# Three groups of 128x2048 products moved from VectorE to GpSimd in a two-layer kernel

## The diff under test

Three groups of elementwise products are issued by GpSimd (`blk.gpsimd`) in place of VectorE (`blk.vector`), each of eight instructions of 128x2048 for each of the two sequences: `tf = xnT * rsb` (bf16 inputs, f32 output), and the product `s * g` at the start of the closing block of layer 0 and of layer 1 (all bf16, in place). The first group waits for `asc` of the piece before, which frees `tf`; VectorE's compare and subtract stay where they were. The other two groups wait for semaphores of the block before and, in layer 1, for the load of `g`.

```diff
                             for jj in range(8):
-                                xj = xnT[:, jj * 2048:(jj + 1) * 2048]
-                                inc(v.tensor_mul(tf[:], xj, rsb[:]), "az")
                                 v.wait_ge(sems["asc"], BB["asc"] + 2 * (jj + 1))
                                 v.tensor_tensor(gtb[:], ti, tf2[:], ALU.is_gt)
                                 inc(v.tensor_sub(aqT[:, jj * 2048:(jj + 1) * 2048],
...
+                        @blk.gpsimd
+                        def _(g):
+                            g = DW(g)
+                            g.wait_ge(sems["tc"], BB["tc"])
+                            g.wait_ge(sems["bc"], BB["bc"] + 32)
+                            g.wait_ge(sems["asc"], BB["asc"])
+                            for jj in range(8):
+                                if jj >= 1:
+                                    g.wait_ge(sems["asc"], BB["asc"] + 2 * jj)
+                                inc(g.tensor_mul(tf[:],
+                                                 xnT[:, jj * 2048:(jj + 1) * 2048],
+                                                 rsb[:]), "az")
...
+                        @blk.gpsimd
+                        def _(g):
+                            g = DW(g)
+                            for jj in range(8):
+                                g.wait_ge(sems["sl"], BB["sl"] - 8 + jj + 1)
+                                g.wait_ge(sems["gs"], BB["gs"] - 7 + jj)
+                                sl_ = xnT[:, jj * 2048:(jj + 1) * 2048]
+                                inc(g.tensor_mul(sl_, sl_,
+                                                 gT[:, jj * 2048:(jj + 1) * 2048]), "sg")
+
                         @blk.vector
                         def _(v):
                             v = DW(v)
-                            for jj in range(8):
-                                sl_ = xnT[:, jj * 2048:(jj + 1) * 2048]
-                                inc(v.tensor_mul(sl_, sl_,
-                                                 gT[:, jj * 2048:(jj + 1) * 2048]), "sg")
...
+                            @blk.gpsimd
+                            def _(g):
+                                g = DW(g)
+                                g.wait_ge(sems["dg"], BB["dg"] + 16)
+                                for jj in range(8):
+                                    g.wait_ge(sems["we"],
+                                              BB["we"] - 32 + 4 * (jj + 1))
+                                    seg = xnt1[:, jj * S:(jj + 1) * S]
+                                    inc(g.tensor_mul(seg, seg,
+                                                     qT[:, jj * S:(jj + 1) * S]),
+                                        "sg")
+
                             @blk.vector
                             def _(v):
                                 v = DW(v)
-                                v.wait_ge(sems["dg"], BB["dg"] + 16)
-                                for jj in range(8):
-                                    seg = xnt1[:, jj * S:(jj + 1) * S]
-                                    inc(v.tensor_mul(seg, seg, qT[:, jj * S:(jj + 1) * S]),
-                                        "sg")
```

## The computation

```python
# x: (16, 2048, 1024); every step is by token, but the recurrence and the attention
# --- layer 0 ---
xn = layernorm(x)
s = silu(ema_convolution(xn) + xn * omega)          # a two-term recurrence along s
a_scale = max(|xn|, axis=-1) + 1e-8
a_quant = round(clip(xn / a_scale * 127, -128, 127))
g = silu((a_quant @ w_quant.T) * (w_scale * a_scale / 127))
x = x + s * g                                        # product by element
# --- layer 1 ---
xn = layernorm(x)
s = causal_attention(xn)                             # 16 heads of 64, RoPE
g = silu(xn + 0.5 * ffn(layernorm(xn)))              # 1024 -> 4096 -> 1024
x = x + s * g                                        # product by element
```

## Where the time went without the edit

| what | us |
|---|---|
| device time, median of 3 (lowest, highest) | 5317.58 (5314.56, 5320.71) |
| the profiled execution's own time | 5342.33 |
| its span, slowest core | 5340.8 |
| TensorE matmul busy | 2856.2 (53%) |
| VectorE busy | 1794.6 (34%) |
| ScalarE busy | 1240.8 (23%) |
| GpSimd busy, DMA issues and four small memsets alone | 82.5 (2%) |
| mean granted TensorE clock, of full speed | 0.688 |

### Its profile

How to read it: one execution, slowest core, us unless ns; L and a number is a source line. 1 busy time by engine, 2 the same in 40 slices (tenths; PEclk the granted TensorE clock), 3 DMA queues, 4 the chain that set the end, 5 groups by cost and what they waited for, 6 DMA issues and landing times. The chain is left out here.

```text
span 5340.8 us, 38006 instructions; the slowest of 8 cores (5299.2 to 5340.8 us)
## 1 busy us (share of the span) xinstructions
PE 2856.2 (53%) x10487; PEld 1053.2 (20%) x10628; DVE 1794.6 (34%) x2806; ACT 1240.8 (23%) x1641; POOL 82.5 (2%) x130
## 2 busy tenths in 40 slices
PE   1104111131027888777756777766453677776644
PEld 0001110020013333333322211111121221111112
DVE  5586555854321011111137201012335710101233
ACT  1222332132011222222200044433100014443310
POOL 0000000000110000000000000000000000000000
PEclk9977555565557898888889955555577985555556
DMA  1100420025840000000022100000034200000004
GB/s 57 40 0 16 124 81 0 0 81 159 196 107 16 16 3 14 16 16 16 16 61 20 18 0 1 0 1 1 16 111 103 34 0 1 1 0 1 1 16 158
DMA packets 124473, 203.21 MB, mean 38 GB/s; under 512 B 73248, under 2 KB 81440, under 8 KB 122224
## 3 DMA queue, kind: packets, MB, share of 16 engines
q1 hardware_dynamic: 72848, 124.22, 7.2%
q0 software_dynamic: 51424, 76.55, 7.0%
HBM read 183.71 MB, written 50.33 MB: 44 GB/s over the span
## 5 line engine op out<-in xcount | busy, mean ns | idle before, releaser
L1468 PE MATMUL P<-A,A 128*68 128x512 bf16 (+14 forms) x1280 | 603.0, 554 | 402.0 <-DVE A L108 304.2
L108 ACT ACTIVATE A<-P 128x1024 bf16<-128x1024 f32 (+7 forms) x768 | 594.7, 774 | 866.5 <-PE P L1441 834.3
L1124 PE MATMUL P<-A,w1sb 128*128 128x512 bf16 x2006 | 478.1, 401 | 155.6 <-ACT A L108 153.0
L108 DVE TENSOR_TENSOR A<-A,sb 128x128 bf16<-128x128 bf16 x512 | 115.3, 225 | 1294.0 <-ACT A L108 1291.0
L1441 PE MATMUL P<-A,A 64*128 64x512 bf16 (+3 forms) x1280 | 530.7, 557 | 29.1 <-PEq L1426 25.4
L1137 PE MATMUL P<-A,w2sb 128*128 128x512 bf16 x2006 | 452.9, 386 | 10.4 <-ACT A L108 8.0
L108 DVE TENSOR_TENSOR A<-A,A 128x512 bf16<-128x512 bf16 (+4 forms) x464 | 345.5, 747 | 175.0 <-ACT A L108 78.3
L108 ACT ACT_TABLE_LOAD x23 | 29.5, 1283 | 1502.2 <-PE P L1441 945.2
L108 DVE SCALAR_TENSOR_TENSOR A<-P,A 128x512 f32<-128x512 f32 x64 | 44.3, 692 | 916.9 <-PE P L1137 916.9
L108 ACT ACTIVATE A<-A,sb 128x512 bf16<-128x512 f32 (+2 forms) x208 | 209.6, 1008 | 596.2 <-DVE A L108 562.6
L820 PE MATMUL P<-A,wqT 128*128 128x512 bf16 x500 | 117.9, 397 | 414.0 <-DVE A L108 413.5
(11 more groups left out here) (77 smaller groups left out, 1974.5 us busy)
## 6 DMA issues: line engine op xcount, KB each, us to landing
A<-x SPq DMA_DIRECT2D x64, 512.0 KB, 4.3
x1sc<-A SPq DMA_DIRECT2D x32, 512.0 KB, 5.6
scb<-fc1s POOLq DMA_DIRECT2D x8, 2048.0 KB, 14.2
scb<-fc2s POOLq DMA_DIRECT2D x32, 512.0 KB, 5.6
A<-x1sc SPq DMA_DIRECT2D x32, 512.0 KB, 5.5
out<-A SPq DMA_DIRECT2D x32, 512.0 KB, 3.7
xn1sc<-A SPq DMA_DIRECT2D x32, 256.0 KB, 2.8
w1sb<-fc1q POOLq DMA_DIRECT2D x8, 1024.0 KB, 20.1
```

The costliest lines, as they stand in the source:

```text
L108: res = f(*a, **k)
L1124: last = t.matmul(pf[ft % 4][:, 0:TCW], w1sb[:, jj * F_FFN + ft * 128: jj * F_FFN + (ft + 1) * 128], hsl[:, jj * TCW:(jj + 1) * TCW], star ...
L1468: last = t.matmul(pso[li][0:65 + i_, pa:pa + pl], vext[:, kt * TROW + VROW * h: kt * TROW + VROW * h + 65 + i_], ptb[:, base + pa - c["q0r ...
```

## Measured

The edit cost 2.1% of the run time.

| what | before | after |
|---|---|---|
| device time, median (lowest, highest), us | 5315.44 (5312.61, 5550.81) | 5428.06 (5420.93, 5628.12) |
| executions | 10 | 10 |
| ratio, 95% interval | | 1.0207 (1.0195 to 1.0218) |
| span of the profiled execution, slowest core, us | 5340.8 | 5427.4 |
| VectorE busy, us | 1794.6 | 1771.5 |

The kernel became slower by 5315.44 x 0.0207 = 110 us (104 to 116).

A forecast was written before the change was run, and what follows sets the result against it. The prediction took a serial chain, not an engine's total, to bound the kernel where the change acts. With the lock, 5318 + 102 (closing blocks) + 36 (loop) gave about 5455; it predicted 5450 us, range 5385 to 5485.

The forecast's parts named there:

- What bounds the kernel there: Quantising loop and closing blocks: a serial chain bounds, not an engine's total; turn 11.16 us, TensorE idle 10.44 us in layer 0.
- the closing blocks: Closing blocks: 32 products, each 1.30 us on VectorE, now 4.5, plus 102 us, all ahead of TensorE's transposes.
- The price of a product: All three moved groups: every product on GpSimd takes 4.5 us, bf16 ones too; VectorE takes 2.29 with f32 output.
- The loop: Quantising loop: GpSimd's product of the next piece meets VectorE's compare and subtract; plus 36 us if locked, 28 returned if overlapped.
- the two engines exclude each other: Quantising loop: a turn carries 4.66 + 4.5 where it had 6.86, plus 2.3; adds 36 us; two chances in three.
- a true overlap: Quantising loop, rival: a turn falls by 2.3 us, returning 28 us, time 5392; chance is what the lock's two in three leaves.
- A faster kernel: Moved products: GpSimd at VectorE's 1.30 us (bf16) and 2.29 (f32) beside VectorE; only loop overlap counts, 5290 us; faster 0.03.

## Looking back

### Why the prediction was right, and which of its terms were too large

**What bounds the kernel there: right.** The prediction said that the quantising loop and the closing blocks are serial chains, so that a dearer instruction shows in the end in full. In both closing blocks of a sequence (they multiply `s * g` and transpose it back) TensorE waits for the eighth product: from the first product to the first transpose it took 10.6 to 10.9 us before and 33.6 after, with no other engine at work. VectorE's busy time fell by 23 us and the kernel became 110 us slower (ratio 1.0207, 1.0195 to 1.0218).

**The main cause.** `s * g` on GpSimd takes 4.04 us a piece and 0.16 to the next one, against 1.31 us on VectorE, and all 32 of them are on the path: 32 x (4.20 - 1.31) = 93 us. With these two groups alone moved, the kernel took 1.0167 (1.0147 to 1.0187) of the time before, 89 us: four fifths of the whole.

**The price of a product: direction right, size missed.** The prediction took 4.5 us for each, reasoning that an engine that fetches its two operands in turn needs twice VectorE's 2.29; how GpSimd fetches its operands, no run here shows. It measured 4.04, and 4.20 with the gap. So the closing blocks were put at 102 us where 93 were due. The Trainium skill, GPSIMD Engine Reference, section 3.1, has 4497 ns for an addition of 2048 fp32 elements; with bf16 inputs, and f32 or bf16 output alike, this trace has 4044 ns, and the measurement decides.

**The loop: mechanism right, size missed.** In the quantising loop VectorE compares and subtracts one piece while GpSimd multiplies the next. Two chances in three went to the case that the two engines exclude each other while both read two inputs from SBUF; the rest went to a true overlap, which would have made each turn of the loop shorter. The exclusion is what happened. Compare (2.29 us), product (4.04) and subtract (2.29) run one behind the other in 8.34 us; VectorE's subtract shows 5.98 us because it is held until GpSimd's product ends, and GpSimd's product shows 6.1 us because it was held by the compare. A turn went from 11.16 to 12.59 us. When compare and subtract took their second operand from PSUM (which leaves out the rounding correction), with the same starts, they kept 2.28 us each, the product 4.07, and the turn fell to 8.72 us. The Trainium skill, SBUF — State Buffer, section "Who interferes with whom", says that a VectorE instruction with two SBUF inputs contends with a GpSimd instruction that reads SBUF, over a shared pair of ports that is an exclusive lock; the trace agrees, 5.98 us for an instruction of 2.29. The term was put at plus 36 us and was 23 by the trace (2 x 11.4); with the loop alone moved the kernel took 1.0039 (1.0002 to 1.0075) of the time before. The prediction counted 4.66 + 4.5 = 9.16 us for the three operations of a turn, and they took 8.34: 0.46 of the difference is the product's price, and the rest, 0.36, is that the second and the third each begin their work 0.14 us before the one ahead ends, and that the gap of 0.08 us between compare and subtract is gone. That the 0.14 us is start-up work which needs no operand is likely and not shown.

**The other side.** A faster kernel needed GpSimd to keep VectorE's pace and run beside it. Neither holds: the all-bf16 product costs 3.3 times as much there (4.04 us against 1.22), and the two engines exclude each other. Nor does a smaller share help: with two of the eight products on GpSimd and six on VectorE at once, the eight took 15.15 us where VectorE alone took 10.44, and the kernel took 1.0075 (1.0042 to 1.0109) of the time before, of which these blocks account for 19 us.

**The sum.** By the trace of one core, closing blocks 2 x (23.0 + 22.7) and loops 2 x 11.4 make 114 us; 110 were measured (104 to 116). The prediction's terms were 102 and 36, 138 us, against 91 and 23 in this trace: the loop's term was 13 us too high and that of the closing blocks 11. That the 5450 is only 22 us off the measured 5428 owes 5 us to its being set below its own sum of 5455.

### What to carry to other kernels

Before an instruction is moved to an idle engine, ask whether the old engine was what the path waited for at that point: here the path was a chain of single instructions, and the only thing that counted was the price of one, 4.20 us in place of 1.31. Where VectorE and GpSimd each had an instruction with two SBUF inputs, in the loop as in the divided closing blocks, there was no overlap: their times added, and the one that looks slow in the profile (5.98 us for a subtract of 2.29) is the one that was held. A held instruction counts as busy, so busy time doesn't show it. If the two must work side by side, one operand of VectorE's in PSUM freed both here (turn of 8.72 us, 11.16 on VectorE alone).

### What the runs showed of the hardware beyond that

- GpSimd's product costs the same with f32 and with bf16 output, 4.04 us; VectorE's costs 2.29 and 1.22. What VectorE gains from an all-bf16 form is lost in the move, so a product of the two `s * g` groups lost more by it (2.8 us) than the loop's (1.8).
- The granted clock of the second sequence's output projection (128x512 matmuls, without pause) differed from core to core in the same execution of the kernel before: 0.79 to 0.81 on four cores, 68 to 70 us for the stage, and 0.94 to 0.96 on the other four, 58 to 59 us. In the profiled execution of the changed kernel all eight had 0.94 to 0.96. On core 0, the slowest before, the stage took 58.3 us before and 58.6 after. The change is not shown to be the cause; a stage compared on one core alone can be 10 us off by it.
